# Two 0/1 matrices made by one VectorE operation each, and a bias added to whole tiles

**Profiler page.** The page is one execution under the profiler, slowest core; times in us unless marked ns, Lnnn a source line. Parts: engine busy times, 40 slices in busy tenths (PEclk is TensorE's granted clock), DMA queues, the critical chain, the costliest instruction groups (busy, mean ns, idle before and its releaser), DMA issues.

```text
span 246.4 us, 3080 instructions; the slowest of 8 cores (245.7 to 246.5 us)
## 1 busy us (share of the span) xinstructions
PE 236.2 (96%) x1194; PEld 192.7 (78%) x1194; DVE 146.7 (60%) x260; ACT 86.1 (35%) x150; POOL 63.5 (26%) x64
## 2 busy tenths in 40 slices
PE   5998998999999999999999999999999999999992
PEld 4756786448888888877799999888888888888891
DVE  4579399658598953684038376527976692235231
ACT  3127685440011554701068833345201125440000
POOL 5115798422200040071038763060020000000000
PEclk9999999999999999999999999999999999999999
DMA  6999999399700444300400450220000004001111
GB/s 105 308 285 316 280 343 317 92 308 304 255 3 0 170 136 161 144 0 0 141 30 3 170 170 3 96 67 21 1 0 0 3 0 170 0 4 41 46 43 51
DMA packets 11844, 28.26 MB, mean 115 GB/s; under 512 B 1090, under 2 KB 2394, under 8 KB 10800
## 3 DMA queue, kind: packets, MB, share of 16 engines
q1 hardware_dynamic: 11216, 26.81, 34.0%
q0 software_dynamic: 512, 1.12, 1.8%
q10 hardware_dynamic: 96, 0.08, 0.1%
HBM read 22.69 MB, written 5.83 MB: 116 GB/s over the span
## 4 chain that ended last, share of the span: by engine, by line
PE 81%; DVE 9%; DMA 3%; ACT 3%; issue 1%; POOL 0%; SPq 0%; DVEq 0%; ACTq 0%
PE ps_o L1080 12%; PE ps_o L1082 12%; PE ps_o L1081 11%; PE ps_h L1069 9%; PE ps_h L1070 9%; PE ps_h L1074 9%; DMA x_sb<-in_x 3%; DVE h_lo L632 2%; PE ps_x L1016 2%; DVE spread L730 2%; PE ps_h L1145 2%; PE ps_o L1159 2%; PE ps_o L1160 2%; PE ps_h L1146 2%; PE ps_o L1161 2%; PE ps_h L1147 2%
## 5 line engine op out<-in xcount | busy, mean ns | idle before, releaser
L632 DVE TENSOR_TENSOR h_lo<-whole,h_hi 128x512 fp32r<-128x512 f32 (+1 forms) x40 | 31.2, 784 | 49.1 <-ACT h_hi L457 49.0
L1080 PE MATMUL ps_o<-w_hi,h_hi 128*128 128x512 f32 (+1 forms) x128 | 50.7, 396 | 0.0
L1082 PE MATMUL ps_o<-w_hi,h_lo 128*128 128x512 f32 (+1 forms) x128 | 49.1, 384 | 0.0
L1081 PE MATMUL ps_o<-w_lo,h_hi 128*128 128x512 f32 (+1 forms) x128 | 49.1, 384 | 0.0
L1069 PE MATMUL ps_h<-y_hi,w_hi 128*128 128x512 f32 x120 | 47.0, 392 | 0.9 <-ACT h_hi L457 0.8
L1070 PE MATMUL ps_h<-y_hi,w_lo 128*128 128x512 f32 x120 | 46.7, 389 | 0.0
L456 ACT ACTIVATE whole<-ps_h,columns 128x512 f32<-128x512 f32 (+1 forms) x40 | 26.1, 652 | 52.9 <-PE ps_h L1074 40.1
L1074 PE MATMUL ps_h<-y_lo,w_hi 128*128 128x512 f32 x120 | 32.1, 389 | 0.0
L435 ACT ACTIVATE y_hi<-ps_x 128x512 fp32r<-128x512 f32 (+1 forms) x16 | 8.8, 552 | 60.6 <-DVE ps_x L615 47.6
L1082 PEld LDWEIGHTS ps_o<-w_hi,h_lo 128*128 128x128 f32 x128 | 24.1, 188 | 5.0
L1080 PEld LDWEIGHTS ps_o<-w_hi,h_hi 128*128 128x128 f32 x128 | 24.1, 188 | 4.7 <-issue 0.2
(11 more groups left out here) (154 smaller groups left out, 332.2 us busy)
## 6 DMA issues: line engine op xcount, KB each, us to landing
raw<-in_L_cond_ff_w SPq DMA_DIRECT2D x3, 1024.0 KB, 17.4
x_sb<-in_x SPq DMA_DIRECT2D x3, 1024.0 KB, 6.0
out<-x_sb SPq DMA_DIRECT2D x3, 1024.0 KB, 3.9
early<-in_L_cond_ffada_w SPq DMA_DIRECT2D x4, 512.0 KB, 10.4
raw<-in_L_cond_ada_w SPq DMA_DIRECT2D x2, 1024.0 KB, 14.5
raw<-in_L_cond_ssm_w SPq DMA_DIRECT2D x2, 1024.0 KB, 13.3
raw<-in_L_cond_bwd_w SPq DMA_DIRECT2D x2, 1024.0 KB, 9.6
x_sb<-in_x SPq DMA_DIRECT2D x2, 512.0 KB, 7.7
```

The costliest lines, as they stand in the source:

```text
L632: nc.vector.tensor_tensor(h_lo[:, m, 0:width], whole[:, m % 2, 0:width], h_hi[:, m, 0:width].bitcast(F32), ALU.subtract).then_inc(pipe.h_l ...
L1080: nc.tensor.matmul(to, hi, w2_hi[:, m, part], start=(m == 0), stop=False)
L1081: nc.tensor.matmul(to, hi, w2_lo[:, m, part], start=False, stop=False)
L1082: return nc.tensor.matmul(to, lo, w2_hi[:, m, part], start=False, stop=(m == M - 1))
```

**Timings so far.**

| what | value |
|---|---|
| time, median of 3 runs | 250.02 us (249.84 to 251.25) |
| the profiled execution's own time | 250.0 us |
| its span (slowest of 8 cores; all 245.7 to 246.5) | 246.4 us |
| TensorE busy | 236.2 us, 96% |
| VectorE busy | 146.7 us, 60% |
| ScalarE busy | 86.1 us, 35% |
| GpSimd busy | 63.5 us, 26% |
| chain that ended last | PE 81%, DVE 9%, DMA 3%, ACT 3% |

**Reference program.**

```python
shift, scale, gate_msa = split(silu(t) @ ada_w + ada_b, 3)
norm = layernorm(x) * (1 + scale) + shift;  norm = where(m, norm, 0)
fwd, bwd = (gelu(norm @ w1 + b1) @ w2 + b2 for ssm and bwd weights)   # position by position
x = x + gate_msa * where(m, fwd + bwd, 0)
shift_mlp, scale_mlp, gate_mlp = split(silu(t) @ ffada_w + ffada_b, 3)
ff_norm = layernorm(x) * (1 + scale_mlp) + shift_mlp
out = x + gate_mlp * (gelu_tanh(ff_norm @ ff_w1 + ff_b1) @ ff_w2 + ff_b2)
```

**Change tried.**

`pick` is made by one reduction of the unit matrix in place of four copies, `spread` by one copy of `pick` with each column repeated four times in place of four copies of blocks of the unit matrix. The addition of 1.0 to the scale columns, an operation of its own, becomes the scalar of the operation that adds the bias. In the second pass the table row `gate_b2` (bias times gate, as the new code uses it) is added to all tokens of a tile at once, ahead of the wait for the product, and no longer to each PSUM bank. `K` is 4, `B` 32, `PER` 4, `J` 4.

```diff
             dve.wait_ge(ident_ready, 1)
-            for k in range(K):
-                rows = slice(B * k, B * k + B)
-                nc.vector.tensor_copy(pick[rows, :], ident[rows, rows]).then_inc(pick_ready, 1)
+            nc.vector.tensor_reduce(pick[:, :], ident.rearrange("p (k b) -> p b k", k=K), AX.X, ALU.add
+                                    ).then_inc(pick_ready, 1)
...
             nc.vector.tensor_copy(columns[:, :], ps_h[0][:, 0:2 * M + 2 * K]).then_inc(columns_ready, 1)
-            dve.wait_ge(columns_ready, 1)
-            nc.vector.tensor_scalar(scale_col, scale_col, 1.0, None, ALU.add).then_inc(columns_ready, 1)
             find_3()
...
-                nc.vector.tensor_tensor(table[:, first:end, :], bias,
-                                        bank[:, B * first:B * end].rearrange("p (k b) -> p k b", b=B), ALU.add
-                                        ).then_inc(kept, 1)
+                nc.vector.scalar_tensor_tensor(out=table[:, first:end, :], in0=bias, scalar=plus,
+                                               in1=bank[:, B * first:B * end].rearrange("p (k b) -> p k b", b=B),
+                                               op0=ALU.add, op1=ALU.add).then_inc(kept, 1)
...
-            dve.wait_ge(columns_ready, 2)
-            keep(0, scaleT, ps_o[K - 1], scale_col, 0, K)
+            dve.wait_ge(columns_ready, 1)
+            keep(0, scaleT, ps_o[K - 1], scale_col, 1.0, 0, K)
...
                 if m == 2:
-                    for k in range(K):
-                        rows = slice(B * k, B * k + B)
-                        nc.vector.tensor_copy(
-                            spread[rows, :].rearrange("p (b q) -> p b q", q=PER),
-                            ident[rows, rows].rearrange("p (b o) -> p b o", o=1).to_broadcast([B, B, PER])
-                        ).then_inc(spread_ready, 1)
+                    dve.wait_ge(pick_ready, 1)
+                    nc.vector.tensor_copy(spread[:, :].rearrange("p (b q) -> p b q", q=PER),
+                                          pick[:, :].rearrange("p (b o) -> p b o", o=1).to_broadcast([P, B, PER])
+                                          ).then_inc(spread_ready, 1)
...
                         low_hidden(g_, s)
+                        if r:
+                            nc.vector.tensor_tensor(tokens, tokens, table_b[:, 1:2, :].to_broadcast([P, J, D]), ALU.add
+                                                    ).then_inc(g_.biased, 1)
+                            dve.wait_ge(g_.biased, J * N + t + 1)
                         dve.wait_ge(g_.o_summed, s + 1)
                         for j in range(J):
                             if r:
                                 nc.vector.tensor_tensor(ps_o[j][:, :], ps_o[j][:, :], gate_b, ALU.mult
-                                                        ).then_inc(g_.biased, 1)
-                                dve.wait_ge(g_.biased, J * s + j + 1)
-                                nc.vector.tensor_tensor(ps_o[j][:, :], ps_o[j][:, :], gate_b2, ALU.add
                                                         ).then_inc(g_.gated, 1)
```

More of the change, by code:

```diff
@@ L473, in _ @@
             cut_w1(3)
-            act.wait_ge(columns_ready, 2)
+            act.wait_ge(columns_ready, 1)
             def cut_weights(m):
@@ L701, in add_parts, with keep @@
                 nc.vector.tensor_tensor(whole[:, i % 2, :], bank[:, :], rows, ALU.add).then_inc(parts_ready, 1)
-            def keep(i, table, bank, bias, first, end):
+            def keep(i, table, bank, bias, plus, first, end):
                 dve.wait_ge(first_done, i + 1)
                 bias = bias[:, first:end].rearrange("p (k o) -> p k o", o=1).to_broadcast([P, end - first, B])
-                nc.vector.tensor_tensor(table[:, first:end, :], bias,
-                                        bank[:, B * first:B * end].rearrange("p (k b) -> p k b", b=B), ALU.add
-                                        ).then_inc(kept, 1)
+                nc.vector.scalar_tensor_tensor(out=table[:, first:end, :], in0=bias, scalar=plus,
+                                               in1=bank[:, B * first:B * end].rearrange("p (k b) -> p k b", b=B),
+                                               op0=ALU.add, op1=ALU.add).then_inc(kept, 1)
                 dve.wait_ge(kept, i + 1)
-            dve.wait_ge(columns_ready, 2)
-            keep(0, scaleT, ps_o[K - 1], scale_col, 0, K)
+            dve.wait_ge(columns_ready, 1)
+            keep(0, scaleT, ps_o[K - 1], scale_col, 1.0, 0, K)
             for k in range(K - 1):
                 modulate(b, 0, k, ps_o[k], scaleT[:, k, :])
-            keep(1, shiftT, ps_h[1], shift_col, 0, 1)
+            keep(1, shiftT, ps_h[1], shift_col, 0.0, 0, 1)
             add_shift(b, 0, 0, ps_o[0], shiftT[:, 0, :])
-            keep(2, shiftT, ps_x[1], shift_col, 1, K)
+            keep(2, shiftT, ps_x[1], shift_col, 0.0, 1, K)
             add_shift(b, 0, 1, ps_o[1], shiftT[:, 1, :])
@@ L988, in _ @@
                                 ).then_inc(columns_turned, 1)
-            pe.wait_ge(pick_ready, K)
+            pe.wait_ge(pick_ready, 1)
             for k in range(K):
@@ L1110, in later_table @@
                 if i == 0:
-                    pe.wait_ge(spread_ready, K)
+                    pe.wait_ge(spread_ready, 1)
                 pe.wait_ge(parts_ready, 5 + i)
```

**After the run.** Run time went down by 1.1%.

| | before | after |
|---|---|---|
| time, median of 4 runs | 250.25 us (249.84 to 251.25) | 247.57 us (247.20 to 247.77) |
| profiled execution's own time | 250.0 us | 247.2 us |
| slowest core's span in it (page) | 246.4 us | 245.4 us |
| VectorE busy | 146.7 us | 142.9 us |

The ratio is 0.9893 (95% interval 0.9876 to 0.9911): 2.68 us less. The forecast was 248.9 us. The span fell by about a microsecond only; the rest is gone from the part of the time that lies behind the span.

The account below looks back on a forecast made before the run. The prediction took TensorE to set the time (busy in 96% of the span), so VectorE's savings count only where TensorE waits. It summed 250.02 - 0.99 - 0.15 = 248.9 us, 8 times in 10 between 248.1 and 249.9.

Parts of the forecast that it names:

- the edit of the second pass: VectorE's rescue of tiles with too many masked tokens, behind a branch and absent from the profile: claimed worth nothing.
- One copy for four: VectorE's making of spread beside GpSimd's subtractions: one copy claimed to cost 1.27 us, freeing 3.8 us, most of it slack.
- TensorE loses 0.99 us by the wait for a low half: First layer: TensorE's next step began at 42.78 instead of 41.79 us; the 0.99 us claimed to come back.
- all that follows to move forward together: Mod tables behind the first layer's wait claimed to move forward with the chain; the second layer then TensorE's own work.
- The link in the chain ahead of the first scale: VectorE's addition of 1.0 to the scale columns at 15.75 us: dropping it claimed to bring 0.15 us.
- The shorter `pick`: Making of pick before the first tile: claimed to end before that tile's input arrives, so bringing nothing.
- The sum of the executed edits: Whole kernel: 0.99 us from TensorE's wait and 0.15 us from the scale columns, taken off 250.02 us.

**Why the prediction was wrong, though its path was right.**

The main cause of the measured gain was not in the forecast at all. The kernel takes 2.68 us less, and about 1.6 of them lie behind the last instruction of the span. There the kernel before fetches one more packet of instructions (at 249.2 us, where the span ended at 246.5), and a run's time exceeds the slowest core's span by 3.3 to 3.4 us instead of 1.8. Whether this happens hangs on the length of VectorE's program, executed or not. With 711 instructions the cost is there, with 696, 699, 703, 704 and 715 it isn't. The kernel after, filled up to 711 with instructions that are never executed, took 249.24 us and fetched the late packet again; the kernel before, with four such instructions added, took 248.38 us against 250.13 and fetched it no longer. The other part of the gain, about 1 us, is the executed work, as forecast.

The step that failed: the forecast said that the edit of the second pass "is worth nothing here", as its block stands behind a branch and no line of it is in the profile. Made alone on the kernel before, that edit took 1.6 us off (248.76 against 250.37 us) with the same executed instructions. The shortening of the executed part removes the same fetch by itself (with the second pass put back the kernel took 248.09 us and had no late packet), so the two gains behind the span don't add up. The sum started from the measured time of 250.02 us, of which 3.5 us lie outside the span of 246.5, and held those as fixed.

The rest of the forecast, point by point:

- One copy for four, at a quarter of 5.06 us: right, 1.32 us measured for 1.27.
- TensorE loses 0.99 us by the wait for a low half, and it comes back: right in kind, and 0.87 us came back. That is the difference between 18.73 us from the start of `spread` to TensorE's first product of the second layer before and 17.86 us after (means of 8 cores that lie within 0.06 us). The loss was about 0.1 us larger than sized, as the product behind the wait took 0.50 us and not 0.39. The forecast took all that follows to move forward together; but the last low half of the layer then fell beside a subtraction of GpSimd and took 0.91 us instead of 0.69, and TensorE waited 0.46 us for the next table instead of 0.25. By time, with the four copies put back in the kernel after, it was 0.5 us (248.16 against 247.64, four runs each, which nearly touch); by the mean span of all cores and runs 0.8 us.
- The link in the chain ahead of the first scale: 0.20 us in the trace for 0.15 forecast.
- The shorter `pick`, said to end before the input arrives: so it was on four cores of the kernel before (0.72 us of waiting on the slowest). On the other four VectorE went on to the input at once, at 6.71 us, when the four copies of `pick` had ended. But there too it waited again for the tile's next part (1.19 us on one of them), so nothing of the 0.43 us saved is seen to be left.
- The sum of the executed edits, 1.14 us: the two terms of the trace make 0.87 + 0.20 = 1.07 us. By time it is 0.89 us (0.60 to 1.08) between two kernels with the late fetch, 250.13 and 249.24; between two without it it is 248.76 - 247.64 = 1.12 us, or 0.74 us from the kernel before with four instructions added (248.38 us, another chip). The mechanism was right, and the sum at most a little too large.

So the forecast of 248.9 us was that of the span alone; 250.25 - 1.07 - 1.6 = 247.6 us is what the measured terms give with the missing one, for 247.57 measured.

The Trainium skill, Runtime: NRT & Kernel Launch, section Instruction fetch mechanics, says that a taken branch whose target isn't in the window of pages at hand makes the sequencer fetch the target's page before it goes on. In the trace instructions are fetched near the jump over the block (q14 and q8 between 243 and 246 us before the change), though no row names the jump; and it adds that the length of the program decides whether one more fetch comes about 2.4 us after the packet that every kernel here has just behind its span (at 246.8 us before the change). The section gives blocks of 16 KiB; in the page of the kernel before the packets of q8 have that size (11 of them make 0.18 MB) and those of q14 half of it (9 make 0.07 MB).

Open is what behind the span waits for the packet: that the later end and the packet come and go together is shown, that the one waits for the other is inferred. Open is also how wide the band of lengths around 711 is, as only six lengths were run. The block that is jumped over is the last part of VectorE's program, so its end and the place where the jump lands move together, and no run tells which of the two counts. That the program is VectorE's follows from the padding, which changed that program alone; that q14's late packet is its own is inferred from this and not read from a row.

**What to carry to other kernels.**

Subtract the slowest core's span from the run's time before and after a change: when this rest moves, the cause is not on the path that the profile draws, and a window of the DMA view beyond the span shows whether a fetch came or went. A change of a few instructions in VectorE's program, even in a block that is never entered, shifted the time by 1.6 us here (the other engines' programs were not tried); when two versions differ by that order, pad the never-entered block by a few instructions and measure again before the gain is put down to the edit. On the path itself the rule held: count what the engine that bounds the kernel lost by the wait (0.99 us), not what the other engine saved (3.7 us), and look at the next wait behind it: the work that moved forward fell beside GpSimd's, and 0.2 us was lost again.

**What the runs showed of the hardware.**

- Four extra instructions that are never executed made a kernel faster: 248.38 us with them, 250.13 without (ratio 0.9938, 95% interval 0.9922 to 0.9955). Nineteen of them cost nothing in the kernel after (247.64 against 247.57 us), fifteen cost 1.7 us (249.24).
- The part of the time behind the slowest core's span is steady: 1.80 to 1.84 us in the four runs of the kernel before with the second pass alone edited, 3.26 to 3.61 us in the seven runs of the kernel before beside it.
- A copy of 32 elements a partition took 0.17 us at 5.9 us, and one of 128 elements 1.22 to 1.32 us in the stretch in which GpSimd subtracts without a pause, on 32 partitions as on 128. The low halves took 1.44 to 1.80 us there, 0.91 us where only the end of a subtraction of GpSimd fell beside them (45.79 us after the change) and 0.69 us where none did (47.15 us before it). What a VectorE operation costs is read from its own stretch.
